# The output's stores are issued by ScalarE instead of SyncE in an audio tower kernel

### What does this kernel compute?

```python
h = conv(x)                    # 16 taps along the sequence, 64 -> 64, w = cos(ph)*w_real - sin(ph)*w_imag
h = h + ssm(layernorm(h))      # 2 layers on sequences of length 1
h = h + ffn(layernorm(h))

def ssm_block(x):              # length 1: the scan is one step from h0 = 0
    xs, gate = split(layernorm(x) @ in_w + in_b)
    xc = silu(xs * conv_w[last] + conv_b)
    dt, Bm, Cm = split(xc @ xproj_w)
    dt = softplus(dt @ dtproj_w + dtproj_b)
    y = dt * xc * sum(Bm * Cm) + D_param * xc
    return (y * silu(gate)) @ out_w + out_b + x

def ffn(x):                    # 8 experts, the two best of each token
    cw = top-2 weights of softmax(x @ gate_w + gate_b)
    return sum(cw[:, e] * (gelu(x @ W1[e] + b1[e]) @ W2[e] + b2[e]) for e in range(8))
```

### What does the change do?

ScalarE waits for its own copy of the chunk into `acc` and then issues the two transfers of the output on its own queue. The function `store` of SyncE and its 16 calls are gone; its other transfers keep their order. The last wait for all stores stays with SyncE. The wait of the copy for the stores of the chunk before it is unchanged.

```diff
@@ SyncE
-            def store(c):
-                n = size(c)
-                sp.wait_ge(acc_ready, c + 1)
-                sp.dma_start(out_pairs[:, bass.ds(start(c), n), :],
-                             acc[0:U - 1, 0:n * 128].rearrange("u (g n) -> u g n", g=n)).then_inc(s_out, 16)
-                sp.dma_start(out_last[:, bass.ds(start(c), n), :],
-                             acc[U - 1:U, 0:n * 128].rearrange("u (g n) -> u g n", g=n)[:, :, 0:D]).then_inc(s_out, 16)
...
             with sp.Fori(3, 7) as i:
...
                 cw_in(3, i + 1)
-                store(i)
                 cw_out(i + 2)
...
             cw_in(2, 8)
-            store(7)
             cw_in(3, 8)
...
             cw_in(3, 15)
-            store(14)
-            store(15)
             sp.wait_ge(s_out, 32 * NCH)
@@ ScalarE, to_tokens(c)
                 act.wait_ge(tok_done, c + 1)
                 reuse(act, s_out, 32 * c)
                 act.copy(acc[:, 0:128 * size(c)], YB[0:U, 0:128 * size(c)]).then_inc(acc_ready, 1)
+                n = size(c)
+                act.wait_ge(acc_ready, c + 1)
+                act.dma_start(out_pairs[:, bass.ds(start(c), n), :],
+                              acc[0:U - 1, 0:n * 128].rearrange("u (g n) -> u g n", g=n)).then_inc(s_out, 16)
+                act.dma_start(out_last[:, bass.ds(start(c), n), :],
+                              acc[U - 1:U, 0:n * 128].rearrange("u (g n) -> u g n", g=n)[:, :, 0:D]).then_inc(s_out, 16)
```

More of the change, by code:

```diff
@@ L472, in _ @@
             cw_in(3, 2)
-            store(0)
             keep_c(5)
@@ L481, in _ @@
             cw_in(3, 3)
-            store(1)
-            store(2)
             keep_h2(4)
@@ L509, in _ @@
             cw_in(2, 9)
-            store(8)
             cw_in(3, 9)
@@ L526, in _ @@
             cw_in(3, 11)
-            store(9)
             keep_h2(12)
@@ L533, in _ @@
             cw_in(1, 12)
-            store(10)
             cw_in(2, 12)
@@ L543, in _ @@
             cw_in(3, 13)
-            store(11)
-            store(12)
             cw_out(14)
@@ L550, in _ @@
             cw_in(2, 14)
-            store(13)
             cw_in(3, 14)
```

### What did one profiled run look like?

The page is one execution under the profiler, slowest core; times in us unless marked ns, Lnnn a source line. Parts: engine busy times, 40 slices in busy tenths (PEclk is TensorE's granted clock), DMA queues, the critical chain, the costliest instruction groups (busy, mean ns, idle before and its releaser), DMA issues. The chain is left out here.

```text
span 721.8 us, 12435 instructions
## 1 busy us (share of the span) xinstructions
PE 693.0 (96%) x4045; PEld 407.9 (57%) x4045; DVE 466.6 (65%) x884; ACT 484.8 (67%) x589; POOL 391.4 (54%) x295
## 2 busy tenths in 40 slices
PE   8889999999999999999999899999999999989897
PEld 7766655565555555565655454565655555445453
DVE  4443747677767768586756747677785858776532
ACT  1335486868868686868778495776868595878452
POOL 2233615656584647475582744666567636645624
PEclk9999999999999999999999999999999999999999
DMA  4100006031241505050412304142131403150423
GB/s 116 43 1 28 1 1 151 15 109 42 70 96 38 141 2 135 13 150 14 125 38 71 94 16 109 41 124 67 44 95 42 124 14 96 42 134 19 132 73 80
DMA packets 37505, 49.57 MB, mean 69 GB/s; under 512 B 5660, under 2 KB 31184, under 8 KB 37456
## 3 DMA queue, kind: packets, MB, share of 16 engines
q1 hardware_dynamic: 37374, 48.68, 25.6%
q10 hardware_dynamic: 82, 0.26, 0.2%
HBM read 36.86 MB, written 4.33 MB: 57 GB/s over the span
## 5 line engine op out<-in xcount | busy, mean ns | idle before, releaser
L951 ACT ACTIVATE gl<-hid,vcol 128x944 f32<-128x944 f32 x128 | 134.3, 1049 | 80.1 <-PE hid L2312 67.9
L2326 PE MATMUL ysum<-gl,w2s 128*64 128x472 f32 x512 | 129.0, 582 | 7.6 <-DVE ys L1692 7.0
L1692 DVE SCALAR_TENSOR_TENSOR ys<-ysum,vcol,cwb 128x472 f32<-128x472 f32 x128 | 90.2, 705 | 68.0 <-PE ysum L2326 48.8
L629 POOL TENSOR_TENSOR ya<-ys,ya 128x472 f32<-128x472 f32 x96 | 114.8, 1196 | 30.6 <-DVE ys L1692 24.4
L587 POOL TENSOR_TENSOR lnr<-lnve,nhalf 118x8 f32<-118x8 f32 x48 | 79.8, 1667 | 56.5 <-DVE lnve L1549 33.2
L597 POOL TENSOR_TENSOR u<-xc,u 128x944 f32<-128x944 f32 x32 | 70.9, 2220 | 65.0 <-ACT u L911 64.9
L602 POOL TENSOR_TENSOR bcl<-bcp,bch 128x472 fp32r<-128x472 f32 x32 | 40.5, 1271 | 77.8 <-ACT bch L935 77.8
L2312 PE MATMUL hid<-ah,w1h 64*128 64x472 f32 x256 | 59.5, 461 | 2.4 <-ACT gl L951 2.0
L2259 PE MATMUL ring<-xc,wdt 128*128 128x472 f32 x128 | 56.5, 575 | 0.5 <-DVE bcp L1586 0.4
L2253 PE MATMUL ring<-xc,xpw 128*64 128x472 f32 x256 | 56.4, 563 | 0.0
L2326 PEld LDWEIGHTS ysum<-gl,w2s 128*64 128x64 f32 x512 | 27.9, 135 | 49.1 <-issue 26.5
(11 more groups left out here) (215 smaller groups left out, 1440.1 us busy)
## 6 DMA issues: line engine op xcount, KB each, us to landing
cwb<-cw_rows SPq DMA_DIRECT2D x96, 236.0 KB, 4.8
cwb<-cw_rows SPq DMA_DIRECT2D x64, 118.0 KB, 3.1
xs<-in_x_dram SPq DMA_DIRECT2D x16, 250.0 KB
cfd<-cf SPq DMA_DIRECT2D x16, 236.0 KB, 2.6
h2d<-h SPq DMA_DIRECT2D x16, 236.0 KB, 2.4
out_dram<-acc SPq DMA_DIRECT2D x16, 234.0 KB
w1f<-in_L_ffn_W_dram SPq DMA_DIRECT2D x2, 256.0 KB
cw_rows<-cwT SPq DMA_DIRECT2D x16, 29.5 KB, 1.6
```

What stands on the lines that cost most here:

```text
L629: pool.tensor_tensor(dst[:, 0:w], ys[e % NYS][:, 0:w], src[:, 0:w], ALU.add)\
L951: act.activation(both(gl[e % NGL], c), pair(hid, c), ACT.Gelu, bias=b1c[:, e:e + 1]).then_inc(gelu_done, 2)
L1692: dve.scalar_tensor_tensor(ys[e % NYS][:, 0:w], YB[:, 0:w], b2c[:, e:e + 1], cwb[:, e, 0:w], ALU.add, ALU.mult)\
L2326: mm = pe.matmul(YB[rows(p), 0:width(c)], w2s[:, e, :], gl[e % NGL][:, half(p, c)], start=True, stop=True)
```

### How fast was the old version?

| | |
|---|---|
| median of 3 runs | 726.99 us |
| profiled execution: its own time, span | 723.76 us, 721.8 us |
| TensorE (PE) busy | 693.0 us, 96% |
| ScalarE (ACT) busy | 484.8 us, 67% |
| VectorE (DVE) busy | 466.6 us, 65% |
| GpSimd (POOL) busy | 391.4 us, 54% |
| granted TensorE clock, mean | 0.997 of full |
| DMA queue q1: share of 16 engines | 25.6% |

### Faster or slower?

Run time went up by 2.1%.

The changed kernel takes 743.0 us (median of 4 runs, 739.03 to 746.2) against 728.02 us for the kernel before beside it: a ratio of 1.0208, 95% interval 1.0148 to 1.0268, so 15 us or 2.1% slower. In a second comparison, run beside some of the experiments, it took 741.72 us against 725.17 us, a ratio of 1.0222 (1.0181 to 1.0263).

The account below looks back on a forecast made before the run. The prediction took TensorE, busy 96% of the span, as the bound; 15 copies at a mean 0.5 us of delay reaching it gave 7.5 us, hence 734.5 us, 1.0% slower, with a range of 728.5 to 743 us.

Parts of the forecast that it names:

- What goes into ScalarE's stream: Behind 15 of the 16 copies into acc, issuing two stores plus waiting for the copy was to add about 1.1 us each.
- The issues: Issuing one chunk's two stores was to take ScalarE about 1.0 us, as on SyncE (0.342 + 0.672 us).
- The wait was underrated: ScalarE's wait for its own copy was to add roughly 0.1 us, the overlap of the next instruction with the copy's end.
- How much reaches TensorE: Of each copy's added ScalarE time, 0.5 us was to reach TensorE in the mean: 15 x 0.5 = 7.5 us.
- 0.34 us of slack in the loop: In a loop iteration, ScalarE's free time from the copy's end (368.61) to the gelu's start (368.95), held by TensorE.
- The 0.75: Delay passing to TensorE in the loop iteration read: about 1.1 - 0.34 = 0.75 us.
- The slack argument: Only ScalarE's added time beyond the free time behind the copy was to reach TensorE; 0.34 us free in the loop.
- By which path: In the loop, ScalarE runs without gap to two xc activations (end 373.92); TensorE's next weight load follows at 373.97.
- The other side: SyncE, freed of 16 us of stores, could load expert weights earlier; VectorE's wait for them is 14.1 us.

### Why the prediction had the sign and mechanism right and the size wrong

The prediction was 734.5 us, 7.5 us more than before; the kernel took 743.0 us, 15 us more than the 728.02 us of the kernel before beside it.

**Main cause.** ScalarE waits for its own copy and issues two transfers at a place in its ordered stream behind which TensorE has little slack: in the hardware loop ScalarE's next instruction comes 1.24 us later, and the product of TensorE that depends on it 1.25 us later. Measured: with SyncE still doing the stores and ScalarE only waiting and issuing two tiny transfers at this place, the kernel took 739.31 us against 726.93. With the real stores on ScalarE's queue, but issued later, where ScalarE waits for TensorE anyway, it took 726.56 us against 726.93. With the same queue and transfers and SyncE just as free, no loss can be told from noise (ratio 0.9981 to 1.0039) once the place is another.

**What goes into ScalarE's stream: said 1.1 us for a chunk, was 1.37 us at the first copy and, by an estimate, 1.71 us in the hardware loop.** At five other copies outside the loop, behind which ScalarE had no free time, it was 1.25 to 1.29 us. The issues were forecast well from SyncE's rows (1.01 us there, 0.96 us on ScalarE). The wait was underrated. The wait takes away the 0.1 us by which two instructions overlapped, and short steps between copy, issues and next instruction add up. At the first copy ScalarE's next instruction started 1.84 us after the copy's start, against 0.47 us before; in the loop it was 2.18 us, against 0.94 us with a wait for TensorE in it.

**How much reaches TensorE: said 0.5 us as a mean of the chunks, was 0.8 us.** This is the step that failed most. The prediction found 0.34 us of slack in the loop and derived 0.75 us there, then took less as the mean since some chunks would hide a part, with no row for that. (The 0.75 mixes two starting points: the 1.1 us count from 0.1 us before the copy's end, the 0.34 us from its end. Counted alike, 1.0 - 0.34 = 0.66 us.) In the loop 1.20 to 1.25 us passed. Over the whole kernel: in a second comparison the changed kernel was 16.5 us slower (741.72 against 725.17), about 4.7 us of that by the clock (below), so 11.8 us by delay, 11.8 / 15 = 0.79 us a chunk, an estimate. The chunks agree: twelve of the 15 ran at full clock both in the trace of before and in one of the changed kernel, and they are 0 to 1.22 us longer, 0.70 us in the mean; the other three held a fall of the clock in one of the two. So some chunks did hide a part, as was said, but less of it. The slack argument itself holds: with only the larger transfer moved, behind the same wait, the kernel took 728.75 us, and 3.6 us were lost instead of 16.5.

**By which path: said through the xc activations, was through an earlier one as well.** The prediction let the delay reach TensorE through the two activations that make `xc`. But ScalarE's cast to `ah`, between the gelu and those, is delayed first; VectorE's `al` needs `ah`, and TensorE waits for `al` before it overwrites the bank of PSUM from which `al` was read. In the kernel before `al` ended at 291.81 us and the product began at 291.95 us; after the change TensorE stands 0.97 to 1.14 us there in the loop. The xc activations follow the cast with only a load of ScalarE's activation table (1.28 us) between, so that path has no slack either, and the prediction's number for it would have been the same. The table of engines hides this: ScalarE looks idle a third of the time, and only 0.35 us of it lies behind this copy.

**The granted clock: left out, cost about 4.7 of 16.5 us by an estimate.** The changed kernel's mean clock was 0.991 over six executions, that of the kernel before 0.998 over twelve. Half a clock loses half the time that it lasts, so the loss is the span times what is missing to 1: 0.0087 x 737 = 6.4 us against 0.0023 x 722 = 1.7 us. It takes TensorE as the bound throughout, and the size is loose: two executions of the changed kernel with a mean clock of 0.998 took 735.17 and 739.03 us. In one execution of the changed kernel TensorE stood 1.13 us for `al` in a chunk of the loop, and 1.3 us after it went on the clock fell from 2.4 to 1.2 GHz for 6.5 us, which cost 3.25 us. With four extra products in this gap of each loop chunk none of 8 loop chunks in two profiled executions showed a fall behind it (3 of 8 without them), but the time was only 1.7 us lower (739.98 and 741.72 us), inside the spread. In that filled kernel the clock fell behind another stand for `al` instead, of 1.36 us at 545 us, which the kernels without the delay don't have. So the falls seen here lie behind stands of TensorE, and the delay makes more of these. But in the kernel with late stores stands of 1.77 and 2.42 us were followed by none, and the kernel before has a fall of its own. Why one stand is followed by a fall and another is not stays open, and so does how much a kernel with all gaps filled would win back.

**The other side: said that SyncE's freed queue might win time on the expert weights; it won nothing.** VectorE's wait for them was 14.1 us before and 14.5 us after. SyncE, which had waited 106 us for the copy, waited longer for others, most for `cwT`, ScalarE's copy of the turned expert weights: 273.7 us grew to 358.6 us. The Trainium skill, page "DMA: Bandwidth & Descriptors", section "Issuing engines are not separate DMA queues", says that transfers of the scalar and sync engines run on the same 16 DMA engines. The traces agree in that the 3.85 MB which left SyncE's queue took its share of the 16 engines from 25.6% to 22.9%, while ScalarE's rose from 0.2% to 2.1%. One wait did grow: GpSimd's for the shifted copy `h2d`, from 1.2 to 8.3 us. It cost nothing that can be seen, as it is 9.2 us in the kernel with late stores, which takes the time of before.

### What carries over to other kernels?

A transfer is issued by the engine that made the data only if that engine has slack right behind it: measure the slack at that place, by the first instruction of another engine that depends on the next one in the stream, and not by the engine's busy share. If the engine has to issue it, put the issue a stage later, ahead of an instruction that waits for someone else; there the same two issues cost nothing that could be told from noise (726.56 against 726.93 us), while right behind the copy they cost 2%. Count an engine's wait for its own last instruction as the loss of the overlap and the short steps on both sides (here 0.3 to 0.75 us, the larger value by the estimate for the loop), and in a kernel bound by TensorE add what new stands cost in clock.

### What did the runs show that was not expected?

- An issue's time has little to do with its bytes: 234 KB were issued in 0.326 us and 1 KB in 0.634 us, on ScalarE as on SyncE (0.342 and 0.672 us). Alone on SyncE's queue the 1 KB transfer still took 0.67 us, so it isn't its place behind the other; 4 KB from two partitions took 0.24 us. Why the store of one partition is the dearest stays open. Moving the cheap-looking 1 KB transfer as well cost 13.0 of the 16.5 us.
- An issue on ScalarE ran under an activation that was under way, where the copy that it waits for had long ended: it began 0.17 us after the start of a gelu of 1.05 us.
- A stand of TensorE of 1.1 us, in a kernel where it is 94% busy, was followed by half a clock for 6.5 us in one chunk and by nothing in another; mean clocks of this kernel ran from 0.986 to 0.998 in six executions, and its times from 744.35 to 735.17 us at the two ends.
